# Edge vectors read from free PSUM columns, and x, y, z summed by one reduction in halves of a group

**Trace summary.** How to read it: one execution, slowest core, us unless ns; L and a number is a source line. 1 busy time by engine, 2 the same in 40 slices (tenths; PEclk the granted TensorE clock), 3 DMA queues, 4 the chain that set the end, 5 groups by cost and what they waited for, 6 DMA issues and landing times.

```text
span 4183.2 us, 87271 instructions
## 1 busy us (share of the span) xinstructions
PE 3987.2 (95%) x21614; PEld 2969.8 (71%) x21614; DVE 2751.3 (66%) x9433; ACT 1659.9 (40%) x4501; POOL 3077.3 (74%) x3154
## 2 busy tenths in 40 slices
PE   6999999999999999999979999999999998999997
PEld 4677777777777777777757777777777776777765
DVE  3566776767676776767646666666666666666665
ACT  4244444444444444444423333333333333333333
POOL 3777777777777777777747777777777777777774
PEclk9899999999999999999979899899899899898898
DMA  8533333333333333333323333333333333333333
GB/s 269 155 89 93 89 91 90 91 93 88 94 89 91 90 91 92 88 93 90 91 61 87 87 91 91 88 91 87 92 88 90 88 92 92 87 92 88 91 90 68
DMA packets 388405, 396.94 MB, mean 95 GB/s; under 512 B 187200, under 2 KB 320960, under 8 KB 388352
## 3 DMA queue, kind: packets, MB, share of 16 engines
q0 software_dynamic: 150528, 257.10, 24.5%
q1 hardware_dynamic: 220976, 112.64, 10.7%
q10 hardware_dynamic: 16848, 26.60, 1.8%
HBM read 331.60 MB, written 64.43 MB: 95 GB/s over the span
## 4 chain that ended last, share of the span: by engine, by line
PE 48%; POOL 31%; issue 14%; DMA 4%; DVE 2%; ACT 1%; POOLq 0%; SPq 0%; ACTq 0%; DVEq 0%
PE bank L781 47%; POOL gath L492 31%; DMA gath<-f,ints 2%; DMA ysb<-in_y 1%; DVE prod L1004 0%; DMA xT<-in_xT 0%; ACT two L756 0%; DVE prod L1007 0%; DVE stats L1042 0%; PE bank L803 0%; DVE prod L1001 0%; PE bank L804 0%; SPq L366 0%; POOLq L130 0%; DVE dots L993 0%
## 5 line engine op out<-in xcount | busy, mean ns | idle before, releaser
L492 POOL DMA_INDIRECT gath<-f,ints x3136 | 3041.3, 970 | 1004.7 <-issue 968.5
L781 PEld LDWEIGHTS bank<-sel,prod 128*128 128x128 f32 x12544 | 1716.4, 200 | 648.2 <-DVE prod L1007 202.8
L781 PE MATMUL bank<-sel,prod 128*128 128x64 f32 x12544 | 1662.9, 278 | 132.4 <-DVE prod L1007 112.8
L781 PE MATMUL bank<-weights,h 128*128 128x384 f32 x3136 | 1421.3, 537 | 0.0
L1001 DVE TENSOR_TENSOR prod<-bank,gath 128x256 f32<-128x256 f32 x1568 | 663.7, 423 | 817.7 <-PE bank L781 783.7
L781 PEld LDWEIGHTS bank<-weights,h 128*128 128x128 f32 x3136 | 521.9, 199 | 362.4 <-issue 244.1
L988 DVE TENSOR_TENSOR gy<-gath,ysb 128x768 f32<-128x768 f32 x392 | 376.4, 960 | 419.5 <-DMA gath<-f,ints 418.9
L664 ACT ACTIVATE zsum<-bank 128x161 f32<-128x161 f32 x392 | 119.6, 305 | 1123.8 <-PE bank L781 1118.8
L1004 DVE TENSOR_TENSOR prod<-bank,gath 128x192 f32<-128x192 f32 x1568 | 545.0, 348 | 0.0
L576 ACT ACTIVATE h<-bank 128x512 f32<-128x512 f32 x588 | 351.1, 597 | 432.3 <-PE bank L781 423.7
L781 PE MATMUL bank<-ea,weights 32*128 32x512 f32 x784 | 452.8, 658 | 8.0 <-DMA ea<-in_ea 4.6
(11 more groups left out here) (76 smaller groups left out, 2505.7 us busy)
## 6 DMA issues: line engine op xcount, KB each, us to landing
gath<-f,ints POOLq DMA_INDIRECT x3136
acc<-zsum SPq DMA_DIRECT2D x392, 80.5 KB
rows_in<-acc SPq DMA_DIRECT2D x98, 161.0 KB, 2.6
ea<-in_ea SPq DMA_DIRECT2D x196, 64.0 KB
xn<-in_x SPq DMA_DIRECT2D x14, 560.0 KB, 4.8
f<-two ACTq DMA_DIRECT2D x14, 560.0 KB, 5.2
base<-base SPq DMA_DIRECT2D x14, 560.0 KB
xT<-base SPq DMA_DIRECT2D x49, 160.0 KB, 2.9
```

The lines of the kernel that those rows point to most:

```text
L492: nc.gpsimd.indirect_dma_start(g_out, None, f_dram[l][:, :], bass.IndirectOffsetOnAxis(ap=idx, axis=0)).then_inc(done, 16)
L781: return nc.tensor.matmul(out, lhsT, rhs, start=start, stop=stop)
```

**Old kernel.**

| what | value |
|---|---|
| time, median of 3 | 4184.01 us (4182.8 to 4186.7) |
| profiled execution: its time, its span | 4185.06 us, 4183.2 us |
| busy: TensorE matmul, weight load | 3987.2 us (95%), 2969.8 us (71%) |
| busy: VectorE, ScalarE, GpSimd | 2751.3 us (66%), 1659.9 us (40%), 3077.3 us (74%) |
| chain that ended last | TensorE 48%, GpSimd 31%, issue 14%, DMA 4% |
| granted TensorE clock, 400 to 1900 us and 2400 to 4100 us | 1.00 and 0.91 |
| gathers in these two stretches | 1179 and 1334 |
| one `gy` (128x768), one `dots` addition (128x256) | 960 ns, 429 ns |
| one `sel` product (128x512) | 682 ns |

**Computes.**

```python
w = silu(edge_length_embedded @ fc_W1 * c) @ fc_W2 * c
ys0, ys1 = y0[edge_src], y1[edge_src]          # 64 scalars, 32 vectors
e0, e1 = edge_attr[:, :1], edge_attr[:, 1:]
mid_a = w_a * ys0 * e0
mid_d = w_d * einsum('euc,ec->eu', ys1, e1) * c   # the dot products over x, y, z
mid_b = (w_b * ys0)[:, :, None] * e1[:, None, :]
mid_c = (w_c * e0)[:, :, None] * ys1
z = zeros.at[edge_dst].add(concatenate(...))
out = C_S * self_connection + C_X * (z @ W_l2)
```

**Change tried.** ScalarE copies a group's edge numbers from SBUF into 32 unused columns of one bank of edge weights (`y_ps`), once per group, and the 16 slot numbers once into the other bank (`slot_ps`). VectorE reads them there for `gy` and for both large steps of `sel`. The two additions of `dots` become one reduction over x, y, z, and `gy` and the reduction are done in two halves of four tiles, each with its own gather semaphore. VectorE's order changes: the `sel` product and all of `dots` now follow the fourth product of the group, and the block moments follow the second product. Waits on ScalarE's copy and on the weights keep the bank's columns in order.

```diff
@@ build
+        y_ps = bank[3][:, 2 * WN:2 * WN + 4 * TILES].rearrange("p (t c) -> p t c", c=4)
+        slot_ps = bank[4][:, 2 * WN:2 * WN + SLOTS]
@@ edge_pool
-                    gather_tile(gath[:, b, t, :], ints[:, b, t:t + 1], L.n, e["gathered"][b])
+                    gather_tile(gath[:, b, t, :], ints[:, b, t:t + 1], L.n, e[f"gathered_half{t // HALF}"][b])
@@ edge_act
+            def y_in(g, pairs):
+                act.wait_ge(e["loaded"][g.b], g.slot_count(32))
+                act.wait_ge(e["w"], g.times(PAIRS, pairs))
+                nc.scalar.activation(y_ps, ysb[:, g.b], ACT.Copy).then_inc(e["y"], 1)
...
                     zrows(g.plus(-1))
+                if g.has(1):
+                    y_in(g.plus(1), 3 - PAIRS)
@@ block.scalar
+            nc.scalar.activation(slot_ps, c_(C_SLOT, SLOTS), ACT.Copy)
@@ vector helpers
-        def vector_times_y(rows, y):
+        def vector_times_y(rows, y, h):
...
-        def sum_xy(out):
-            return nc.vector.tensor_tensor(out, gy[:, :, 0:MV], gy[:, :, MV:2 * MV], ALU.add)
-
-        def sum_z(out):
-            return nc.vector.tensor_tensor(out, out, gy[:, :, 2 * MV:DV], ALU.add)
+                gy[:, half_of(h), :].rearrange("p t (c u) -> p t c u", c=3),
+                rows[:, half_of(h), 0:DV].rearrange("p t (c u) -> p t c u", c=3),
+                y[:, half_of(h), 0:3].unsqueeze(3).to_broadcast([P, HALF, 3, MV]), ALU.mult)
+
+        def sum_xyz(out, h):
+            return nc.vector.tensor_reduce(out[:, half_of(h), :], gy[:, half_of(h), :].rearrange("p t (c u) -> p t u c", c=3),
+                                           AXX, ALU.add)
@@ edge_dve
-                if q == 0:
-
-                    dve.wait_ge(e["dots"], g.times(DOTS, DOTS))
+                if q % 2 == 0:
+
+                    dve.wait_ge(e["dots"], g.times(DOTS, q + 2))
+                if q == 2 and g.has(1):
+
+                    dve.wait_ge(e["y"], g.times(1, 2))
...
+                    if g.has(-1):
+
+                        dve.wait_ge(e["w"], g.times(PAIRS, 2 - PAIRS))
+                    slots = slot_ps if g.has(-1) else c_(C_SLOT, SLOTS)
                     step(nc.vector.tensor_tensor(
                         sel[:, d, :, NB - 1, :], rel[:, :].unsqueeze(2).to_broadcast([P, TILES, SLOTS]),
-                        c_(C_SLOT, SLOTS).unsqueeze(1).to_broadcast([P, TILES, SLOTS]), ALU.is_equal))
+                        slots.unsqueeze(1).to_broadcast([P, TILES, SLOTS]), ALU.is_equal))
...
                     own(4)
+                    if g.has(-1):
+
+                        dve.wait_ge(e["w"], g.times(PAIRS, 1))
...
-                        ysb[:, b].unsqueeze(3).to_broadcast([P, TILES, NB - 1, SLOTS]), ALU.mult))
+                        y_ps.unsqueeze(3).to_broadcast([P, TILES, NB - 1, SLOTS]), ALU.mult))
+            def dot(g, h):
+
+                dve.wait_ge(e[f"gathered_half{h}"][g.b], g.slot_count(16 * HALF))
+                vector_times_y(gath[:, g.b], y_ps, h).then_inc(e["dots"], 1)
+                dve.wait_ge(e["dots"], g.times(DOTS, 2 * h + 1))
+                sum_xyz(dots[:, g.b % 2], h).then_inc(e["dots"], 1)
...
-                        if q < 2:
-                            prep(after, q)
-                        else:
-                            dot(after, q - 2)
+                        if q == 0:
+                            prep(after, 0)
                         if q == 3:
-                            dot(after, 2)
+                            prep(after, 1)
+                            dot(after, 0)
+                            dot(after, 1)
```

More of the change, by code:

```diff
@@ L60 @@
 PREP = 6
-DOTS = 3
+HALF = TILES // 2
+DOTS = 4
 SPAN_STEPS = 15
@@ L157, in reused @@
         return self.slot == 0 and (not isinstance(self.i, int) or self.i > 0)
-TAIL = (Block(BLOCKS - 2, 1, (5, 4, 7)), Block(BLOCKS - 1, 2, (3, 0, 1)))
+TAIL = (Block(BLOCKS - 2, 1, (5, 6, 7)), Block(BLOCKS - 1, 2, (2, 0, 1)))
 def block_at(g, lag, c):
@@ L215, in turns @@
 def turns(deep):
-    order = ["l1", "h1"] + (["l2", "h2"] if deep else []) + ["gy", "gd1", "gd2"]
+    order = ["l1", "h1"] + (["l2", "h2"] if deep else []) + ["gy0", "dots0", "gy1", "dots1"]
     for q in range(PAIRS):
@@ L345, in build @@
                 "l1", "h1", "l2", "h2", "w", "prods", "scattered", "evac_b", "evac", "prep", "dots",
-                "projected", "z", "combined", "zsum", "stored", "tick", "done",
+                "projected", "z", "combined", "zsum", "stored", "tick", "done", "y",
                 "turn", "g_gathered", "added", "acc_zeroed")}
-            for n in ("loaded", "ea_in", "gathered"):
+            for n in ("loaded", "ea_in", "gathered_half0", "gathered_half1"):
                 e[n] = [sem(f"e{l}_{n}{b}") for b in range(UNROLL)]
@@ L693, in edge_act @@
                 hidden2(G(None, 0))
+            y_in(G(None, 0), 1)
             groups(act, body, LATE + 2)
@@ L774, in _ @@
             scaled_rows(act)
+            act.wait_ge(s["consts_in"], 16)
+            nc.scalar.activation(slot_ps, c_(C_SLOT, SLOTS), ACT.Copy)
             act.wait_ge(s["flag_set"], 1)
@@ L983, in _, with half_of @@
             choose(pe, edge_pe, edge_pe_general, layers[1])
-        def vector_times_y(rows, y):
+        def half_of(h):
+            return slice(h * HALF, (h + 1) * HALF)
+        def vector_times_y(rows, y, h):
             return nc.vector.tensor_tensor(
-                gy[:, :, :].rearrange("p t (c u) -> p t c u", c=3), rows[:, :, 0:DV].rearrange("p t (c u) -> p t c u", c=3),
-                y[:, :, 0:3].unsqueeze(3).to_broadcast([P, TILES, 3, MV]), ALU.mult)
-        def sum_xy(out):
-            return nc.vector.tensor_tensor(out, gy[:, :, 0:MV], gy[:, :, MV:2 * MV], ALU.add)
-        def sum_z(out):
-            return nc.vector.tensor_tensor(out, out, gy[:, :, 2 * MV:DV], ALU.add)
+                gy[:, half_of(h), :].rearrange("p t (c u) -> p t c u", c=3),
[4 more added lines that the diff above has]
+                                           AXX, ALU.add)
         def pair_products(out, w, rows, dot):
@@ L1121, in prep @@
                     own(4)
+                    if g.has(-1):
+                        dve.wait_ge(e["w"], g.times(PAIRS, 1))
+                    else:
+                        dve.wait_ge(e["y"], 1)
                     step(nc.vector.tensor_tensor(
@@ L1124, in prep @@
                         sel[:, d, :, NB - 1, :].unsqueeze(2).to_broadcast([P, TILES, NB - 1, SLOTS]),
-                        ysb[:, b].unsqueeze(3).to_broadcast([P, TILES, NB - 1, SLOTS]), ALU.mult))
[L1127 to L1131, removed]
-                else:
-                    dve.wait_ge(e["dots"], g.times(DOTS, k))
-                    (sum_xy if k == 1 else sum_z)(dots[:, g.b % 2]).then_inc(e["dots"], 1)
+                        y_ps.unsqueeze(3).to_broadcast([P, TILES, NB - 1, SLOTS]), ALU.mult))
[4 more added lines that the diff above has]
+                sum_xyz(dots[:, g.b % 2], h).then_inc(e["dots"], 1)
             def body(g):
@@ L1154, in body @@
                             block_invert(dve, L.n, blk)
+                        blk = block_at(g, LATE, 2)
+                        if blk:
+                            block_moments(dve, L.n, blk)
                     if q == 2 and L.deep:
@@ L1159, in body @@
                                 block_base(dve, before, j)
[L1160 to L1163, removed]
             first = G(None, 0)
@@ L1166, in edge_dve @@
             prep(first, 1)
-            for k in range(DOTS):
-                dot(first, k)
+            for h in range(2):
+                dot(first, h)
             groups(dve, body, LATE + 2)
@@ L1191, in done @@
                     ins.then_inc(e["turn"], 1)
[L1192 to L1198, removed]
+                for h in range(2):
+                    turn(f"gy{h}")
+                    dve.wait_ge(e["g_gathered"], i * (16 * TILES) + 16 * TILES)
+                    done(vector_times_y(gath[:, 0], ysb[:, 0], h))
+                    turn(f"dots{h}")
+                    done(sum_xyz(dots[:, 0], h))
                 for q in range(PAIRS):
```

**Effect.** New time over old: 1.1469, so slower.

The changed kernel takes 4797.39 us (median of 4 runs), the kernel before 4183.41 us in the same comparison: a ratio of 1.1469, 95% interval 1.1449 to 1.1489. It is slower by 614 us.

The account below looks back on a forecast made before the run. The prediction took GpSimd's gathers to pace both layers of the 4183 us span. Shorter gathers would save about 27 us in the second layer and 15 in the first, together 42: 4142 us, between 4105 and 4186 us.

Parts of the forecast that it names:

- The gathers: GpSimd, both layers: gathers stretched beside VectorE operations with two SBUF inputs get shorter; up to 75 us could go.
- this just fits: Between a group's last product and the next group's first: 2.5 us of VectorE work against about 3 us on TensorE.
- The sums: VectorE, between groups: sums of 0.85 us counted within the 2.5 us; VectorE's work to stay about the same.
- The two layers: Gain by layer: second, with room on TensorE, about 27 of its 37 us; first, nearly bound by TensorE, 15 us.
- The way to a slower kernel that the prediction named: First layer: reduction at twice the additions' time, TensorE waits 0.3 us in 196 groups, gathers unchanged: 4243 us; slower 0.16.

**Why the prediction was wrong.**

**What the change cost, and the cause.** The kernel went from 4183.4 to 4797.4 us because VectorE's selection product has to wait until TensorE has written the next group's first edge weights into the bank that now holds the edge numbers. The waits of the two selection steps alone, put into a kernel that reads everything from SBUF (4199 us without them), gave 4785 us, and only the product was seen to wait. The wait closes a ring: VectorE's product waits for TensorE's weights, and TensorE's scatter waits for VectorE's work behind that product, once per group. TensorE's pauses in this ring lower its clock, and that is the larger part of the loss (below). Reading the edge numbers from PSUM was not needed for it.

**The gathers: right.** The prediction said that GpSimd's gathers set the pace and that some are stretched, 970 ns on average for 946 at the median, by VectorE operations with both inputs in SBUF, so that up to 75 us could go. They went: the mean fell to 945 ns and GpSimd's gathers were busy 2964.7 us instead of 3041.3. With SBUF inputs put back, and the reduction kept, the mean was 976 ns, with gathers of 1.41 and 1.25 us right beside such operations; with the waits as well, and so at the pace of the change, it was 964 ns.
**The step that failed: "this just fits".** The prediction set 2.5 us of VectorE's work (`sel` product, `gy`, sums) against about 3 us of TensorE's other work between the last product of a group and the first of the next. Three things were wrong in it, and the first is the one that cost the time.

- The start. It let the section begin with the end of the fourth product. The diff has a wait for the edge weights in front of the `sel` product, and this was not followed to what TensorE does at that time. In a group of the changed kernel at full clock the section starts 1.26 us after the fourth product, when the weights are done, and TensorE is through with its other work 2.7 us later. Counted from the end of the fourth product TensorE had 3.95 us of other work, and the section would have fitted.
- The end. TensorE waits for the first product as well, so the section to compare is 3.60 us, from the start of `sel` to the end of that product. The 0.9 us that do not fit, and 0.05 us until TensorE starts again, are an idle 0.96 us in such a group.
- The sums. Two reductions took 2 x 593 ns and the two halves of `gy` 2 x 545 ns, for 858 and 960 ns before, 0.46 us more per group. By itself this did no harm: with the halves, the reduction and the new order but no wait for the bank the kernel took 4198.85 us, 1.0031 times the time before (1.0013 to 1.0049).

**The missing term: TensorE's clock.** The prediction had no term for it. In the first layer (400 to 1900 us) the granted clock was 1.00 before and 0.90 after. With everything read from SBUF it was 1.00 without the waits of the selection steps and 0.91 with them, so it was these waits that lowered it. After some of the pauses TensorE's matmuls took 1.97 us for 1.10, at 1.2 GHz instead of 2.4. With one more product per group, whose result is overwritten, placed into TensorE's pause, the clock was 1.00 in both layers and the time 4355.5 us (one run), though TensorE had more to do and every wait was still there. So the low clock carries about 442 of the 614 us, and the ring of waits at full clock the other 172. This split is an estimate, because what the added product itself costs was not measured. The Trainium skill's page "TensorE: Matmul & The Clock Gate", section "HAM oscillation — how this bites in real kernels", tells of a kernel whose TensorE waits between short bursts of matmuls, falls back to half its clock in the wait, and begins each burst slow. The traces here agree in part: groups begin at 1.2 GHz after a pause of about 1 us, but in the second layer only about one in four.

The kernel before had a clock of 0.90 in its second layer too (2800 to 4000 us), and nothing shows that it cost time there: the gathers (913 us) and the pauses of about 0.3 us before them (287 us) fill the 1200 us, so that GpSimd set the pace at 10.19 us per group and TensorE had slack. In the changed kernel TensorE and VectorE take turns on one ring, so a slow clock goes straight into the time.

**The two layers.** At full clock the ring takes 9.84 us per group in the second layer, less than GpSimd's pace, so there the shorter gathers count: with the added product a group took 9.99 us for 10.19 before, which over 196 groups is 39 us, where the prediction said 27. In the first layer TensorE was busy 1495 of 1500 us before, so the pauses of the ring come on top of its work: 11.32 us per group for 10.18, 223 us in all. (That TensorE's full load is the reason is read from the busy times and was not tested.) The difference, 184 us, is about the 172 us left over. The prediction said that the first layer would gain 15 us.

**The way to a slower kernel that the prediction named** was a reduction that takes twice the additions' time, at 4243 us. The reduction took 1.4 times as long, and neither it nor the price was what happened.

**What looked like the cause and was not.** The page after puts 634 us of VectorE's idle time in front of its products down to ScalarE's copy. In the kernel that reads everything from SBUF, with that copy and its wait alone put back, the time was 4198.18 us, the same as without them (4198.85 us). There too VectorE stood idle 521.8 us in front of its products for the copy, and it cost nothing.

**Left open.** Whether VectorE could read the edge numbers from a bank that TensorE does not write at that time, and so keep the 39 us without the ring, was not tried; nor was reading the shared bank without the wait. Why the clock falls after some pauses and not after others of about the same length is open too.

**What to carry to other kernels.**

Data put into unused columns of a bank takes on the timetable of that bank: for each new reader, find when the bank's writer runs, and lay out the reader's work from the end of that write to the next thing that the writer waits for. When an engine off the critical path is given a new wait, ask whether it and TensorE then wait for each other in turn. If so, add the price of a lower clock, which here was more than twice that of the waits at full clock (about 442 us and 172 us). An idle time that the page puts down to some engine is only a cost if what follows is waited for.

**What the runs showed that was not expected.**

- An added TensorE product of 128x384 per group, 0.81 us each, whose result is overwritten, made the changed kernel 442 us faster, and the mean granted clock rose from 0.887 to 0.989.
- With one pause of about 1 us per group the granted clock of the first layer was 0.90 instead of 1.00, TensorE being busy 1381 of 1500 us by the profile, and 1495 before. In the second layer the clock fell after about one such pause in four.
- A `tensor_reduce` over 384 elements with a strided innermost axis took 593 ns, an addition with 256 results 429 ns.
